# A mixture of experts beside a gated recurrence: blocks in the order of their rank within an expert, output parts that wait for counted blocks, x added in the transposed sequence

## What was changed

Blocks are numbered anew: all first blocks of the experts, then all second ones, and so on. The number of each old block in the new order comes from small operations on VectorE, a product on TensorE and a copy on ScalarE. Tokens fill the blocks of their expert in the order of the token tiles. For each output part VectorE counts how many blocks have to be done for it, as one semaphore value for each of the now four yb buffers; SyncE reads these values into registers, waits for them and loads both choices' part of y. x is kept transposed in a tile of its own and added to h there between the blocks, so that the transposed sum is read by the last additions straight from PSUM.

```diff
+    HOME = 4
+    PARTS = [(q, q * NT // 4, NT // 4) for q in range(3)] + [(3, 3 * NT // 4, NT // 8), (3, 7 * NT // 8, NT // 8)]
...
-        xT = f_part
+        xT = sb("xT", [P, T])
-        yb = sb("yb", [P, AHEAD, D])
+        yb = sb("yb", [P, HOME, D])
...
@@ sync, after the weights of the last block
-            for b in range(NB - AHEAD, NB):
-                landed(sp, scattered, b)
-            for q in range(4):
-                y_load(sp, 0, q)
+            sp.wait_ge(home_ready, 1)
+            for w, (_, at, size) in enumerate(PARTS):
+                end = (at + size) // 2 - 1
+                homes = [sp.value_load(home_at[0:1, end, j:j + 1], min_val=16, max_val=16 * (NB // HOME + 1))
+                         for j in range(HOME)]
+                for j in range(HOME):
+                    sp.wait_ge(scattered[j], homes[j])
+                for k in range(TOP_K):
+                    y_load(sp, k, w)
...
+            for b in range(NB - HOME, NB):
+                landed(sp, scattered, b)
@@ gpsimd
-            nc.gpsimd.iota(block_no_of[:, :, :], [[1, NB], [0, GROUP]], base=0, channel_multiplier=0,
-                           allow_small_or_imprecise_dtypes=True).then_inc(numbers_ready, 1)
...
-                    y_rows, bass.IndirectOffsetOnAxis(ap=index[:, b, 1:2], axis=0), yb[:, b % AHEAD, :], None
-                ).then_inc(scattered[b % AHEAD], 16)
+                    y_rows, bass.IndirectOffsetOnAxis(ap=index[:, b, 1:2], axis=0), yb[:, b % HOME, :], None
+                ).then_inc(scattered[b % HOME], 16)
@@ scalar
-                    act.wait_ge(expert_step, 2)
...
+                    act.wait_ge(order_ps_ready, 1)
+                    nc.scalar.activation(block_no_of[:, :, :], bcast(order_ps, [[1, NB], [0, GROUP]]), ACT.Copy
+                                         ).then_inc(order_ready, 1)
...
-            for b in range(NB - AHEAD, NB):
-                landed(act, scattered, b)
-            for q in range(4):
-                y_load(act, 1, q)
@@ vector, routing
+            nc.vector.scalar_tensor_tensor(out=below[:, :, :], in0=bcast(count_up, [[0, 3], [1, E + 1]]), scalar=-ROUND,
+                                           in1=level[:, :, :], op0=ALU.add, op1=ALU.min).then_inc(order_step, 1)
...
+            nc.vector.tensor_reduce(at3[:, :], below[:, :, :], AX.X, ALU.add).then_inc(order_step, 1)
...
-            nc.vector.tensor_scalar(passed[:, :], first_block[:, 0:E], block_at[:, :], None, ALU.is_le
-                                    ).then_inc(expert_step, 1)
+            nc.vector.tensor_scalar(order[:, :], position[:, :], at3[:, 0:1], None, ALU.is_ge).then_inc(order_step, 1)
+            dve.wait_ge(order_step, 4)
+            nc.vector.scalar_tensor_tensor(out=order[:, :], in0=position[:, :], scalar=at3[:, 1:2], in1=order[:, :],
+                                           op0=ALU.is_lt, op1=ALU.mult).then_inc(order_step, 1)
...
-            dve.wait_ge(numbers_ready, 2)
+            dve.wait_ge(order_ready, 1)
...
@@ vector, blocks
-                landed(dve, scattered, c - AHEAD)
+                landed(dve, scattered, c - HOME)
...
+            def with_x(r):
+                dve.wait_ge(h_seq_ready, r + 1)
+                x_seq = xT[:, r * S:(r + 1) * S].rearrange("d (h p) -> d h p", h=2)
+                nc.vector.tensor_tensor(x_seq, by_tile(h_seq[:, r, :]), x_seq, ALU.add).then_inc(with_x_ready, 1)
...
+                if beside(c, 5) is not None:
+                    with_x(beside(c, 5))
+                if c == FIRST + 1:
+                    blocks_until()
+                if c == FIRST + LOOP + 1:
+                    blocks_needed()
+                if c == FIRST + 2 * LOOP + 1:
+                    turns_needed()
@@ vector, end
-            for q in range(4):
-                added(q)
-            dve.wait_ge(base_ready, 4)
-            for n, (q, at, size) in enumerate(OUT_PARTS):
+            for n, (q, at, size) in enumerate(PARTS):
                 tiles = slice(at, at + size)
+                with_h = h_ps[q].rearrange("p (t d) -> p t d", d=D)[:, at - q * QT:at - q * QT + size, :]
+                dve.wait_ge(h_ps_ready, q + 1)
                 for k in range(TOP_K):
-                    dve.wait_ge(y_back[k][q], 16)
+                    dve.wait_ge(y_back[k][n], 16)
...
-                    nc.vector.tensor_tensor(y_back_at[0][:, tiles, :], (base, y_back_at[0])[k][:, tiles, :],
+                    nc.vector.tensor_tensor(y_back_at[0][:, tiles, :], (with_h, y_back_at[0][:, tiles, :])[k],
@@ tensor
-            pe.wait_ge(expert_step, 1)
-            for e in range(E):
-                last = nc.tensor.matmul(expert_ps, passed[:, e:e + 1], ident[:, 0:NB], start=(e == 0), stop=(e == E - 1))
-            last.then_inc(expert_step, 1)
+            pe.wait_ge(order_step, 5)
+            nc.tensor.matmul(order_ps, bcast(at3[:, 2:3], [[0, P]]), order[:, :], start=True, stop=True)
+            nc.tensor.matmul(expert_ps, expert_of[:, :], order[:, :], start=True, stop=True).then_inc(order_ps_ready, 1)
```

More of the change, by code:

```diff
@@ L107, in mixed_layer @@
         rounder = sb("rounder", [P, E])
-        block_at = sb("block_at", [P, 1])
+        numer = sb("numer", [P, 2 * E + 1])
+        eighths = sb("eighths", [P, 2 * E + 1])
+        nth_block = sb("nth_block", [P, 1])
+        expert_of = sb("expert_of", [P, 1])
+        level = sb("level", [P, 3, E + 1])
+        below = sb("below", [P, 3, E + 1])
+        at3 = sb("at3", [P, 3])
+        position = sb("position", [P, NB])
+        order = sb("order", [P, NB])
         row_up = sb("row_up", [P, P, GROUP], F16)
@@ L143, in mixed_layer @@
         index = sb("index", [P, NB, 2], I32)
-        passed = sb("passed", [P, E])
+        ends = NT // 2
+        lead = sb("lead", [1, E, ends - 1])
+        most = sb("most", [1, ends - 1])
+        blocks = sb("blocks", [1, E])
+        until = sb("until", [1, ends - 1, E])
+        needed = sb("needed", [1, ends])
+        buffer_no = sb("buffer_no", [1, HOME])
+        turns = sb("turns", [1, ends, HOME])
+        home_at = sb("home_at", [1, ends, HOME], I32)
         expert_at = sb("expert_at", [1, NB], I32)
@@ L150, in mixed_layer @@
         f_part = sb("f_part", [P, T])
-        xT = f_part
         i_part = sb("i_part", [P, T])
-        base = xn[:, :, 0:D]
+        xT = sb("xT", [P, T])
         turn1, turn2, relu2, lift, value_seq, keep_seq, time_seq = (
@@ L194, in spare @@
             return ap.rearrange(f"p ({' '.join(dims)}) -> p {' '.join(dims)}", **dict(zip(dims, shape)))
-        expert_ps = bank[4][0:1, 0:NB]
+        expert_ps, order_ps = bank[4][0:1, 0:NB], bank[4][:, P:P + NB]
         ONE = NT * E
@@ L199, in mixed_layer @@
         hits, worth, next_logit = spare(4, ONE, NT, E), spare(4, 2 * ONE, NT, E), spare(4, 3 * ONE, NT)
-        run_add, count, count_up = spare(6, ONE, E, NT), spare(6, 2 * ONE, E), spare(6, 2 * ONE + E, E)
+        run_add, count, count_up = spare(6, ONE, E, NT), spare(6, 2 * ONE, E), spare(6, 2 * ONE + E, E + 1)
         place_in, place_of = spare(5, 2 * ONE, NT, E), spare(5, 3 * ONE, NT, E)
@@ L249, in mixed_layer @@
         index_ready = sem("index_ready")
-        expert_step = sem("expert_step")
+        level_step = sem("level_step")
+        level_floor = sem("level_floor")
+        level_ready = sem("level_ready")
+        order_step = sem("order_step")
+        order_ps_ready = sem("order_ps_ready")
+        order_ready = sem("order_ready")
+        buffer_no_ready = sem("buffer_no_ready")
+        count_step = sem("count_step")
+        home_ready = sem("home_ready")
         expert_ready = sem("expert_ready")
@@ L261, in mixed_layer @@
         h_seq_ready = sem("h_seq_ready")
+        with_x_ready = sem("with_x_ready")
         h_ps_ready = sem("h_ps_ready")
-        base_ready = sem("base_ready")
         gathered = [sem(f"gathered{j}") for j in range(AHEAD)]
@@ L272, in mixed_layer @@
         yb_ready = sem("yb_ready")
-        scattered = [sem(f"scattered{j}") for j in range(AHEAD)]
-        y_back = [[sem(f"y_back{k}_{q}") for q in range(4)] for k in range(TOP_K)]
+        scattered = [sem(f"scattered{j}") for j in range(HOME)]
+        y_back = [[sem(f"y_back{k}_{w}") for w in range(len(PARTS))] for k in range(TOP_K)]
         first_added = sem("first_added")
@@ L283, in mixed_layer @@
         NCONST = 13
-        OUT_PARTS = [(q, q * QT, QT) for q in range(3)] + [(3, 3 * QT, QT // 2), (3, 3 * QT + QT // 2, QT // 2)]
         def need(eng, what, c):
@@ L311, in x_load, with y_load @@
             eng.dma_start(in_pairs(xs, q), x_rows[:, 2 * q:2 * q + 2]).then_inc(x_in[q], 16)
-        def y_load(eng, k, q):
+        def y_load(eng, k, w):
+            _, at, size = PARTS[w]
             rows = y_rows[k * T:(k + 1) * T, :].rearrange("(p t) d -> p t d", p=P)
-            eng.dma_start(y_back_at[k][:, q * QT:(q + 1) * QT, :], rows[:, q * QT:(q + 1) * QT, :]
-                          ).then_inc(y_back[k][q], 16)
```

(110 more changed lines are left out.)

## What the kernel has to compute

```python
x = L0_attn_x_t                                   # [8, 256, 128]
xn = _layernorm(x, axis=-1)
x = x + _L0_attn_ref(xn, Wf, Wi, Wh) + _L0_ffn_ref(xn, gate_w, w1, w3, w2)

# attention stand-in: a gated recurrence along the sequence, one weight per feature
diff = softplus(-f_gate) - softplus(-i_gate)
log_f, log_i = -softplus(diff), -softplus(-diff)
h_t = parallel_scan_log(log_f, log_i + log_g(hidden))

# mixture: 8 experts, the best two of each token
expert_weights, expert_indices = top_k(softmax(x @ gate_w), 2)    # weights then normalised to sum 1
for i in range(8):
    wi = where(expert_indices == i, expert_weights, 0).sum(-1)
    out += ((silu(x @ w1[i]) * (x @ w3[i])) @ w2[i]) * wi[..., None]   # 128 -> 512 -> 128
```

## Where the time went without the edit

| | |
|---|---|
| measured, median of three runs | 154.81 us |
| the profiled execution's own time, and its span in the trace | 155.06 us, 153.3 us |
| busy: PE, DVE, ACT, POOL | 133.9, 90.7, 70.7, 90.3 us |
| chain that ended last: PE, DMA, DVE | 74%, 10%, 9% of the span |
| start of the gate products of two neighbouring blocks | 33.47 and 36.26 us |
| first addition of x to h (L772), four in all | 138.08 us, 2.48 us |
| weights w1 and w3: 78 transfers of 256 KB; w2: 4 of 512 KB | queue q1, 25.18 MB with the rest |

### Its profile

The page is one execution under the profiler, slowest core; times in us unless marked ns, Lnnn a source line. Parts: engine busy times, 40 slices in busy tenths (PEclk is TensorE's granted clock), DMA queues, the critical chain, the costliest instruction groups (busy, mean ns, idle before and its releaser), DMA issues.

```text
span 153.3 us, 3740 instructions
## 1 busy us (share of the span) xinstructions
PE 133.9 (87%) x1183; PEld 129.9 (85%) x1183; DVE 90.7 (59%) x246; ACT 70.7 (46%) x150; POOL 90.3 (59%) x111
## 2 busy tenths in 40 slices
PE   6995898699999999999999999999999999993000
PEld 4993796599999999999999999999999999993000
DVE  0789975635666656566466476475574663536283
ACT  3379799435634643653643743653554533210000
POOL 8939106777777777787777777777724233242000
PEclk9999999999999999999999999999999999999655
DMA  4995663888889786889787867879986683101995
GB/s 146 235 309 134 273 189 111 262 271 258 248 193 301 219 286 182 247 241 250 238 278 197 274 239 222 284 202 222 204 275 239 175 233 117 34 17 40 292 343 180
DMA packets 21972, 33.20 MB, mean 217 GB/s; under 512 B 3425, under 2 KB 9570, under 8 KB 21826
## 3 DMA queue, kind: packets, MB, share of 16 engines
q1 hardware_dynamic: 18194, 25.18, 55.1%
q0 software_dynamic: 2496, 5.16, 12.0%
q10 hardware_dynamic: 1264, 2.64, 4.5%
HBM read 28.29 MB, written 4.67 MB: 215 GB/s over the span
## 4 chain that ended last, share of the span: by engine, by line
PE 74%; DMA 10%; DVE 9%; POOL 2%; issue 2%; SPq 1%; POOLq 0%; ACT 0%; DVEq 0%
PE bank L910 44%; PE bank L943 22%; DMA y_back_sb<-y_rows 4%; PE bank L918 3%; DMA xg<-xn_rows,index 2%; DMA xs<-in_L_attn_x_t_dram 2%; PE bank L820 2%; DVE y_back_sb L810 2%; PE bank L894 2%; DVE stats L561 2%; DMA y_rows<-yb,index 1%; POOL xg L421 1%; DVE moments L566 1%; PE bank L832 1%; POOL y_rows L427 1%
## 5 line engine op out<-in xcount | busy, mean ns | idle before, releaser
L910 PE MATMUL bank<-xgT,w_sb 128*128 128x128 f32 x624 | 76.2, 275 | 0.4 <-DVE xgT L720 0.4
L910 PEld LDWEIGHTS bank<-xgT,w_sb 128*128 128x128 f32 x624 | 72.8, 192 | 0.6 <-issue 0.6
L427 POOL DMA_INDIRECT y_rows<-yb,index x39 | 38.9, 997 | 26.4 <-DVE yb L735 18.8
L421 POOL DMA_INDIRECT xg<-xn_rows,index x39 | 38.7, 992 | 19.4 <-issue 10.7
L727 DVE TENSOR_TENSOR hT<-silu,bank 128x512 f32<-128x512 f32 x39 | 26.8, 687 | 36.0 <-PE bank L910 34.8
L943 PE MATMUL bank<-w_sb,hT 128*128 x312 | 41.3, 275 | 0.0
L943 PEld LDWEIGHTS bank<-w_sb,hT 128*128 128x128 f32 x312 | 38.0, 192 | 0.2 <-issue 0.2
L530 ACT ACTIVATE silu<-bank 128x512 f32<-128x512 f32 x39 | 23.3, 597 | 25.6 <-PE bank L910 25.6
L524 ACT ACTIVATE xgT<-bank 128x128 f32<-128x128 f32 x37 | 10.3, 278 | 31.9 <-PE bank L918 31.6
L735 DVE TENSOR_SCALAR yb<-bank,slot_share 128x128 f32<-128x128 f32 x39 | 13.7, 351 | 6.9 <-PE bank L943 6.4
L918 PE MATMUL bank<-ident,xg 128*128 128x128 f32 x39 | 10.7, 275 | 1.5 <-DMA xg<-xn_rows,index 1.5
(11 more groups left out here) (114 smaller groups left out, 111.8 us busy)
## 6 DMA issues: line engine op xcount, KB each, us to landing
w_sb<-in_L_ffn_w_dram SPq DMA_DIRECT2D x78, 256.0 KB
w_sb<-in_L_ffn_w_dram SPq DMA_DIRECT2D x4, 512.0 KB, 7.0
xn_rows<-xn ACTq DMA_DIRECT2D x1, 1040.0 KB
y_back_sb<-y_rows SPq DMA_DIRECT2D x4, 256.0 KB, 5.6
y_back_sb<-y_rows ACTq DMA_DIRECT2D x4, 256.0 KB, 6.0
out_dram<-y_back_sb SPq DMA_DIRECT2D x3, 256.0 KB, 3.4
xg<-xn_rows,index POOLq DMA_INDIRECT x39, 4.0
y_rows<-yb,index POOLq DMA_INDIRECT x39, 3.4
```

Of the source, the lines that this page charges most:

```text
L421: nc.gpsimd.indirect_dma_start(xg[:, j, :], None, xn_rows, bass.IndirectOffsetOnAxis(ap=index[:, b, 0:1], axis=0)).then_inc(gathered[j], 16)
L427: nc.gpsimd.indirect_dma_start(y_rows, bass.IndirectOffsetOnAxis(ap=index[:, b, 1:2], axis=0), yb[:, b % AHEAD, :], None).then_inc(scatter ...
L910: last = nc.tensor.matmul(out_ps[:, chunk], w13_sb[:, c % SETS, m, chunk], xgT[:, c % 2, :], start=True, stop=True)
```

## Expected

From 26 us on, TensorE was taken to bound the kernel at an unchanged 2.79 us per block, so only the two ends change: 154.8 - 6.5 + 0.5 = 148.8 us, range 147.2 to 151.2 us.

## Measured

New time over old: 0.9614, so faster.

The changed kernel took 148.81 us (median of four runs, 148.48 to 149.33), the kernel before 154.87 us beside it (four runs). The ratio is 0.9614 with a 95% interval of 0.9578 to 0.9649. The profiled execution took 149.33 us with a span of 147.5 us; before, the span was 153.3 us.

The account below looks back on a forecast made before the run.

Parts of the forecast that it names:

- The loads leave the path: At the end: y loads run during the last blocks, so the ten additions start near 138.1 us; minus 6.5 us with x.
- The four additions of x disappear: At the end on VectorE: x already lies in h, so its four additions go; counted within the minus 6.5 us.
- Half a microsecond lost at the start: Before the row comparisons: renumbering adds some 1.1 us, 0.65 us hidden behind TensorE's idle products, about 0.5 us not.
- The last part late where few blocks are empty: At the end: at worst the old 144.6 us for parts three and four alone, losing 2 us of the gain.
- Four buffers for y holding up every block: In the blocks: if GpSimd's scatter falls behind 11.2 us, each waits 0.3 us, time near 160 us; chance of slower 0.06.

## Afterwards

### Why the prediction was right

The forecast was 148.8 us: 6.5 us less at the end, 0.5 us more at the start. The time was 148.81 us. The main cause is that the loads of y wait for the 35 used blocks instead of all 39, so that they run behind TensorE's products for the four empty blocks. With that one wait put back to all 39 blocks (as constants, without the register reads) and all else of the change kept, the kernel took 156.44 us, against 155.18 us of the kernel before beside it.

- **The loads leave the path, minus 6.5 us together with x: right.** The forecast put the first of the ten additions at 138.1 us plus the delay of the start; it began at 138.55 us without a wait for a load, against 144.61 us before. The forecast named both reasons, that the last part waits for the counted blocks only and that part 0 needs none of the late ones. Only the first one carries: with one count of all used blocks for every part the kernel took 148.14 us, and with the old order and a wait for 35 blocks 148.46 us. With that one count the scatter of the last used block has landed by 131.6 us, and the loads fit into the 6 us that remain until the transposes.
- **The four additions of x disappear: right, and only because the loads left first.** Before, they ran within the wait for the loads and cost nothing. In the changed kernel, with them put back at the end, the time was 151.29 us, 2.5 us more, of which 1.9 us lie behind the start of the transposes by the profiles. With the loads waiting for all 39 blocks, VectorE stood idle 5.89 us ahead of the first addition of y, longer than the 2.48 us of the four additions, so that x in h could gain nothing there. The two parts of the change are not a sum of separate gains: the second one counts after the first.
- **Half a microsecond lost at the start: right in size, by luck; the step behind it was wrong.** The forecast put 1.1 us of new operations ahead of the comparisons of rows, hid 0.65 us of them behind TensorE's idle products, taken to end when they did before, and kept 0.5 us. The transposes at the end did begin 0.50 us later. But the comparisons came only 0.79 us later and held nothing up: the first was done by 20.86 us, and the inversion began behind the idle products, at 21.33 us. These had moved by 0.58 us themselves, as they follow the renumbering's products on TensorE; 0.43 us of that was there before the renumbering began (the second choice of the tokens came at 14.65 instead of 14.22 us), and 0.15 us is the renumbering. Over all kernels it took 9.10 and 9.12 us from that choice to the list of rows in the two with the old order, 9.26, 9.44 and 9.46 us in three with the new one, and 9.80 us in the fourth, where TensorE's granted clock was at half from 14.6 to 18.0 us. That is 0.14 to 0.36 us for the renumbering at the full clock. The time of that choice itself differs by more, from 13.73 to 14.74 us; what sets it is open.
- **The last part late where few blocks are empty: did not happen.** Four blocks are empty here. How the order does where all 39 are used was not tried; there the loads could not hide behind empty blocks, and loading the early parts first could be worth something, which no run shows.
- **Four buffers for y holding up every block, the way to 160 us: did not happen.** VectorE waited once for a scatter, 0.4 us in all; the products kept their 2.79 us per block.
- **Two smaller terms were missing, and nearly cancel.** The ten additions ran without their 0.47 us wait for the third part (6.0 us instead of 6.6). The end after them grew from 2.1 to 2.95 us: SyncE reads 20 registers among the loads, issues the last pair of loads at 141.04 us and so the first store only at 141.88 us, 1.8 us after its data were there. With four values read once, for all parts, the end took 2.3 us.

### What to carry to other kernels

A wait for all blocks of a fixed grid is worth checking against the blocks that are used: here the last four were empty, and a count of the used ones hid 6 us of loads behind their products. Work that was free because it ran inside a wait turns into the limit once the wait is gone, so remove the two together and test each put back alone. A finer count is worth its register reads only if its waits bind; the profile tells by evenly spaced issues with no wait in front of them.

### What the runs showed of the hardware beyond that

Register reads by SyncE are not free: one took 0.26 us, one with the check of its value about 0.55 us, and four of them with their four waits, already met, held the queue for 2.35 us (loads at 128.41, 131.57, 134.73, 137.88 and 141.04 us).

From issue to the release of a waiting engine, the last scatter of 64 KB took 2.2 us in the kernel before (138.39 to 140.62 us), while the DMA moved at most 66 GB/s. The Trainium skill, "DMA: Bandwidth & Descriptors", section "Anatomy of one DMA — SWDGE (gpsimd) path", gives a DMA about 2 us that do not depend on its size, most of it the confirmation that the last byte has landed. The size agrees; no run here splits it into its parts.

A scatter can land late on a DMA that is nearly idle. In the kernel with the old order and the wait for 35 blocks, the scatter of the last used block took 4.1 us (from 128.19 us), though the DMA moved no more than 78 GB/s in any microsecond from 128 to 132 us. By the packets in the trace, fifteen of its sixteen pieces of 4 KB began at 129.74 to 129.90 us. The last began at 131.20 us, just as a packet of 16 KB of the instruction queue ended (from 129.66 us, 1.55 us long). The kernel before has the same pattern: a packet of instructions from 130.27 us, 1.39 us long, and the last piece of a scatter at 131.64 us. That the two share a DMA engine is inferred from these times; the trace does not name it.

TensorE's granted clock fell from full (2.4 GHz) to half (1.2 GHz) for a stretch ahead of the first block in three of the four kernels with the new order: from 24.0 us in the changed kernel, from 24.3 us in the one with x at the end, and from 14.6 us in the one with one count for all parts. It stayed full there in the fourth and in the two with the old order. Windows of TensorE (from and to, length, its busy time and instructions, granted clock, DMA share, GB/s), first the changed kernel, then the one that waits for all 39 blocks:

```profile
24.00:25.00 1.00, 1.00 (x6) 0.50 0.52 199
25.00:26.00 1.00, 1.00 (x6) 0.50 0.01 2
```

```profile
24.00:25.00 1.00, 1.00 (x10) 1.00 0.23 82
25.00:26.00 1.00, 1.00 (x11) 1.00 0.00 0
```

Until then the engine had run the inversion without a gap, and stood idle 0.17 us ahead of the 24 idle products in the first and 0.18 us in the second. These products then took 4.42 us in the first and 2.78 us in the second. It cost nothing in this pair: the transposes of the third block started at 30.90 and 31.01 us, because in the second kernel TensorE stood idle 0.98 us for the gather. In the kernel with one count the 28 idle products ahead of the inversion took 3.40 instead of 3.16 us. What makes the difference between the kernels is open.
